# Two attention stages run as one pipeline of 64 groups, and a setup in a new order

## What was changed

TensorE, ScalarE, VectorE and GpSimd each run the groups of A and B as one sequence of 64: while the last groups of A are mixed and projected, the first of B are already projected and turned. The sequences at the borders (the first of A, the last of A, the first of B) are written out, and the others stay in loops. In the setup the loads come in another order (angles and the context early, the tokens later), the keys of both stages are made back to back ahead of the folds, on separate banks of PSUM, and the band mask of B is made sequence by sequence inside the groups of A.

```diff
# loads
+            load(int_ids[:, :, :], a["ids"], "d_ids")
+            load(angles[:, 0:32], a["freqs"], "d_ids")
+            load(inv_freq, a["inv_freq"], "d_ids")
+            load(wkv0, a["a_wkva"], "d_kv")
             load(x0T, a["xT"], "d_kv")
...
+            load(ctxT[:, :, :], a["ctxT"], "d_ctx")
+            load(wdq, a["b_wdq"], "d_ctx")
+            load(wkvc, a["b_wkvc"], "d_ctx")
+            load(wkr[0:RK, :], a["b_wkr"], "d_ctx")
+            load(wk_upT, a["a_wkbT"], "d_foldq")
             load(wq_nopeT, a["a_wqnT"], "d_foldq")
...
             load(w_out, a["a_wout"], "d_foldo")
-            load(ctxT[:, :, :], a["ctxT"], "d_ctx")
-            load(wdq, a["b_wdq"], "d_ctx")
-            load(wkvc, a["b_wkvc"], "d_ctx")
-            load(wkr[0:RK, :], a["b_wkr"], "d_ctx")
+            load(X[:, 0:NB, :], a["x"], "d_x")
             load(wuqT, a["b_wuqT"], "d_foldbq")
...
-            sp.wait_ge(sem("A_q"), at("A_q", NG * NB + 1))
+            sp.wait_ge(sem("A_q"), at("A_q", GROUPS))
# TensorE
+            def attend_both():
+                ops = [attend(st) for st in stages]
+                total = 2 * GROUPS
...
+                ops[0]["turn_x"](0)
+                run("queries", 0)
+                for i in range(total + 3):
+                    b, g = divmod(i % GROUPS, NG)
+                    if i < total:
+                        run("queries", i + 1)
+                        run("turn_q", i)
+                    if 2 <= i < total + 2:
+                        run("turn_p", i - 2)
+                    if 3 <= i:
+                        run("project", i - 3)
+                    if i < total:
+                        run("scores", i)
+                    if 2 <= i < total + 2:
+                        run("mix", i - 2)
+                    if i < GROUPS - NG and g == 1:
+                        ops[0]["turn_x"](b + 1)
+                    if GROUPS - NG <= i < total:
+                        ahead = b + 1 if i >= GROUPS else 0
+                        if g == 0:
+                            ops[1]["turn_x"](ahead)
+                        if g == 1:
+                            ops[1]["compress"](ahead)
             keys_values(stages[0])
+            keys_values(stages[1])
             pe.wait_ge(sem("d_const"), 16 * N_CONST)
             n = fold_queries(stages[0], 0)
             turn_keys0(stages[0])
             n = fold_output(stages[0], n)
-            pe.wait_ge(sem("fold_ev"), n)
-            keys_values(stages[1])
             n = fold_queries(stages[1], n)
...
-            attend(stages[0])
-            for n, count in (("lna", NB), ("ot", NB * NG), ("on", NB * NG), ("pt", NB * NG), ("exp", NB * NG),
-                             ("qt", NB * NG), ("qabs", NB * NG + 1), ("u", NB * NG + 1), ("xs", NB + 1)):
-                pe.wait_ge(sem("A_" + n), at("A_" + n, count))
-            attend(stages[1])
+            attend_both()
# ScalarE
+            act.wait_ge(sem("kvcT"), 1)
+            act.activation(kv_cT[0:RK, :], PS[0:RK, 4:6, :], ACT.Copy).then_inc(sem("kvcT"), 1)
             act.wait_ge(sem("ang"), 1)
             act.activation(sines[:, :], sines[:, :], ACT.Sin).then_inc(sem("trig"), 1)
...
+            sequence_act(0, 0, first=True)
+            with act.Fori(1, NB - 1) as b:
+                sequence_act(0, b)
+            sequence_act(0, NB - 1, leaving=True)
+            sequence_act(1, 0, entering=True)
+            with act.Fori(1, NB) as b:
+                sequence_act(1, b)
+            sequence_act(1, NB, last=True)
# VectorE (GpSimd and VectorE have the same borders as ScalarE)
-            dve.wait_ge(sem("d_ids"), 32)
-            dve.wait_ge(sem("d_const"), 16 * N_CONST)
+            dve.wait_ge(sem("d_ids"), 48)
...
+                    rope_tables()
                     dve.wait_ge(s("kvrs"), at(st.name + "_kvrs", 1))
...
+                def key_limits(b):
+                    here = float_ids[:, 2, bass.ds(b, 1)]
+                    ts(band[:, b, :], key_ids, here, -1e30, ALU.is_gt, ALU.mult)
+                    ts(z[:, 0:P], key_ids, here, -8.0, ALU.subtract, ALU.is_lt)
+                def key_mask(b):
+                    dve.scalar_tensor_tensor(band[:, b, :], z[:, 0:P], -1e30, band[:, b, :], ALU.mult, ALU.add)
...
-            for b in range(NB):
-                bb = band[:, b, :]
-                link(ts(bb, key_ids, float_ids[:, 2, b:b + 1], -1e30, ALU.is_gt, ALU.mult))
-                link(ts(z[:, 0:P], key_ids, float_ids[:, 2, b:b + 1], -8.0, ALU.subtract, ALU.is_lt))
-                link(dve.scalar_tensor_tensor(bb, z[:, 0:P], -1e30, bb, ALU.mult, ALU.add))
```

More of the change, by code:

```diff
@@ L53 @@
 EVENTS = {
-    "A": dict(ATTEND, xl=NB + 1, v=4 * NB, sm=GROUPS, kvp=1, kvt=1, kvr=2, kvc=2, kve=1),
-    "B": dict(ATTEND, v=2 * NB, sm=2 * GROUPS, kvp=1, kvt=1, kvr=2, kvc=2, kve=1),
+    "A": dict(ATTEND, xt=NB, xs=NB, xb=NB, q=GROUPS, qabs=GROUPS, u=GROUPS, rope=GROUPS, xl=NB, v=4 * NB, sm=GROUPS, kvp=1, kvt=1, kvr=2, kvc=2, kve=1),
+    "B": dict(ATTEND, v=2 * NB, sm=2 * GROUPS, kvp=1, kvt=1, kvr=2, kvc=1, kve=1),
     "C": dict(y=2 * NE, rs=2, ln=NB, tt=NB, lg=1, gt=1, gb=1, tT=4, gT=1, e=1, th=4, tl=4, t=NB, lgs=1, g=1, x=1),
@@ L371, in start_counts @@
                     eng.sem_inc(sem(f"{st}_{n}"), CREDIT)
-        N_CONST = 7
+        N_CONST = 6
         FOLDS = 4 + 4 + 2 + 4
@@ L379, in load @@
                 sp.dma_start(dst, src).then_inc(sem(s), 16)
+            load(int_ids[:, :, :], a["ids"], "d_ids")
+            load(angles[:, 0:32], a["freqs"], "d_ids")
+            load(inv_freq, a["inv_freq"], "d_ids")
+            load(wkv0, a["a_wkva"], "d_kv")
             load(x0T, a["xT"], "d_kv")
-            load(wkv0, a["a_wkva"], "d_kv")
             load(consts[:, :], a["consts"], "d_const")
             load(rope_x, a["rope_x"], "d_const")
-            load(inv_freq, a["inv_freq"], "d_const")
             load(gamma, a["gamma"].partition_broadcast(P), "d_const")
@@ L389, in _ @@
             load(gate_b, a["gate_b"].partition_broadcast(P), "d_const")
-            load(int_ids[:, :, :], a["ids"], "d_ids")
-            load(angles[:, 0:32], a["freqs"], "d_ids")
-            load(X[:, 0:NB, :], a["x"], "d_x")
+            load(ctxT[:, :, :], a["ctxT"], "d_ctx")
[3 more added lines that the diff above has]
+            load(wk_upT, a["a_wkbT"], "d_foldq")
             load(wq_nopeT, a["a_wqnT"], "d_foldq")
-            load(wk_upT, a["a_wkbT"], "d_foldq")
             for k in range(KD):
@@ L478, in keys_values @@
                     pe.wait_ge(sem("d_ctx"), 64)
-                    pe.wait_ge(sem("A_kvr"), at("A_kvr", 2))
                     for c in range(NC_):
@@ L486, in keys_values @@
                         for k in range(KD):
-                            mm(bank(b // 4, 4, DH)[:, b % 4, 0:RK], ctxT[:, k, b * P:(b + 1) * P], wkvc[:, k, :],
+                            mm(bank(6 + b // 4, 4, DH)[:, b % 4, 0:RK], ctxT[:, k, b * P:(b + 1) * P], wkvc[:, k, :],
                                start=k == 0, stop=k == KD - 1)
-                    pe.wait_ge(st.s("kvc"), at(st.name + "_kvc", 1))
+                    pe.wait_ge(sem("kvcT"), 2)
                     for b in range(NB):
-                        ins = mm(bank(b // 4, 4, DH)[:, b % 4, RK:DH], kv_cT[0:RK, b * P:(b + 1) * P], wkr[0:RK, :],
+                        ins = mm(bank(6 + b // 4, 4, DH)[:, b % 4, RK:DH], kv_cT[0:RK, b * P:(b + 1) * P], wkr[0:RK, :],
                                  start=True, stop=True)
@@ L505, in turn_keys0 @@
                 for b in range(NB):
-                    ins = tr(bank(2 + b // 4, 4, P)[:, b % 4, :], k_tok[:, b, :], ident)
+                    ins = tr(bank((6 if st.x else 0) + b // 4, 4, P)[:, b % 4, :], k_tok[:, b, :], ident)
                 ins.then_inc(st.s("kvt"), 1)
@@ L514, in fold_bank @@
                         pe.wait_ge(sem("fold_lo"), n - 3)
-                return 4 + n % 4
+                return 2 + n % 4
             def fold_queries(st, n):
@@ L590, in scores @@
                     pe.wait_ge(s("max"), at(st.name + "_max", n - 1))
-                    if not st.x:
+                    if not st.x or n < 2:
                         pe.wait_ge(s("exp"), at(st.name + "_exp", n - 1))
@@ L622, in project @@
                     ins.then_inc(s("y"), 1)
[L624 to L654, removed]
+                return dict(turn_x=turn_x, compress=compress, queries=queries, turn_q=turn_q, scores=scores,
+                            turn_p=turn_p, mix=mix, project=project)
@@ new lines, in attend_both, with run @@
+            def attend_both():
+                ops = [attend(st) for st in stages]
+                total = 2 * GROUPS
+                def run(what, i):
+                    which, n = divmod(min(i, total - 1), GROUPS)
+                    n += i - min(i, total - 1)
+                    b, g = divmod(n, NG)
+                    arguments = {"queries": (n, b, g), "turn_q": (n, g), "scores": (n, b, g), "turn_p": (n, g),
```

(194 more changed lines are left out.)

## The computation

```python
x = _layernorm(x + _L0_attn_ref(x, ...))             # stage A
x = _layernorm(x + _L0_xattn_ref(x, ctx, ids, ...))  # stage B
...                                                  # experts, state space, attention, feed-forward

# A: kv_c = layernorm(x @ Wkv_a[:, :64]); k_rope = rope(x @ Wkv_a[:, 64:])
#    scores = (q_nope . k_nope(kv_c) + rope(q_rope) . k_rope) * scale; softmax over the keys; @ Wout
# B: kv_c = ctx @ W_kvc; k_rope = rope(kv_c @ W_kr); q_c = x @ W_dq
#    good = (k_ids <= seg_id) & (k_ids >= seg_id - 8)
#    scores = where(good, scores, -1e30); softmax over the keys; @ W_o
```

## Baseline

| | us |
|---|---|
| median of three runs | 1454.25 (1452.76 to 1456.19) |
| the profiled execution's own time | 1455.01 |
| its span in the trace | 1453.2 |
| TensorE busy | 1321.7 (91%) |
| VectorE busy | 921.5 (63%) |
| ScalarE busy | 762.5 (52%) |
| GpSimd busy | 610.2 (42%) |

### Profiler output for the unedited kernel

One profiled execution on the slowest core, in us unless ns is written; L12 is line 12 of the kernel. 1 busy time (PEld: TensorE's weight loads), 2 busy tenths in 40 slices (PEclk: granted clock), 3 DMA queues, 4 the chain that ended last, 5 costly groups with the idle time before them and its releaser, 6 DMA issues. The chain is left out here.

```text
span 1453.2 us, 23280 instructions
## 1 busy us (share of the span) xinstructions
PE 1321.7 (91%) x6558; PEld 963.7 (66%) x6558; DVE 921.5 (63%) x1655; ACT 762.5 (52%) x1915; POOL 610.2 (42%) x581
## 2 busy tenths in 40 slices
PE   6899997999789999999759985997979999999797
PEld 5678884777568888888435543554536676667487
DVE  5355553777656666666479748975856666666422
ACT  2366563666633333333369827972645555555433
POOL 0243432444224554454069607951424444444322
PEclk7899997999969999999979998999989999999999
DMA  8200006000001111110020003020000000000000
GB/s 329 76 2 1 1 1 258 1 1 1 0 22 45 44 43 55 54 43 0 0 117 1 1 0 117 0 87 1 0 0 1 1 0 1 0 0 1 0 1 29
DMA packets 13892, 48.58 MB, mean 33 GB/s; under 512 B 4304, under 2 KB 5472, under 8 KB 11392
## 3 DMA queue, kind: packets, MB, share of 16 engines
q1 hardware_dynamic: 13824, 47.70, 9.1%
HBM read 46.58 MB, written 1.11 MB: 33 GB/s over the span
## 5 line engine op out<-in xcount | busy, mean ns | idle before, releaser
L1572 POOL TENSOR_TENSOR area_sb<-area_sb 128x512 f32<-128x512 f32 x128 | 162.0, 1293 | 108.4 <-DMA area_sb<-b_rows 97.9
L700 PE MATMUL PS<-parts_sb 128*128 128x512 f32 x768 | 187.5, 401 | 2.8 <-DVE X_sb L1956 2.8
L700 PEld LDWEIGHTS PS<-parts_sb 128*128 128x128 f32 x768 | 145.8, 193 | 35.1 <-DVE X_sb L1956 3.5
L2017 DVE TENSOR_TENSOR_SCAN area_sb<-PS,area_sb 128x512 f32<-128x512 f32 x128 | 153.0, 1221 | 14.1 <-POOL area_sb L1572 5.9
L1551 POOL TENSOR_TENSOR parts_sb<-area_sb,parts_sb 128x512 fp32r<-128x512 f32 x64 | 81.4, 1292 | 149.4 <-ACT parts_sb L1222 149.4
L814 PE MATMUL PS<-area_sb,consts_sb 128*128 128x512 f32 x256 | 132.0, 600 | 0.0
L806 PEld LDWEIGHTS PS<-consts_sb,area_sb 128*128 128x128 f32 x512 | 66.0, 146 | 95.5 <-issue 94.6
L1621 POOL TENSOR_TENSOR area_sb<-area_sb,small_sb 128x1024 f32<-128x1024 f32 x32 | 74.6, 2331 | 117.5 <-DVE small_sb L2103 116.7
L1501 POOL TENSOR_TENSOR area_sb<-area_sb 128x256 f32<-128x256 f32 x66 | 48.4, 734 | 167.9 <-DVE area_sb L1797 167.9
L1216 ACT ACTIVATE area_sb<-area_sb 128x512 f32<-128x512 f32 x64 | 40.4, 633 | 128.4 <-DVE area_sb L1921 128.4
L806 PE MATMUL PS<-consts_sb,area_sb 128*128 128x128 f32 x512 | 79.8, 281 | 29.1 <-DVE area_sb L2017 29.1
(11 more groups left out here) (305 smaller groups left out, 2957.8 us busy)
## 6 DMA issues: line engine op xcount, KB each, us to landing
area_sb<-w SPq DMA_DIRECT2D x16, 512.0 KB, 3.7
area_sb<-b_rows SPq DMA_DIRECT2D x8, 1024.0 KB, 5.6
area_sb<-w SPq DMA_DIRECT2D x16, 256.0 KB, 3.8
area_sb<-a_wqnT SPq DMA_DIRECT2D x1, 2048.0 KB, 12.1
area_sb<-a_wout SPq DMA_DIRECT2D x1, 2048.0 KB, 19.2
area_sb<-b_wo SPq DMA_DIRECT2D x1, 2048.0 KB, 13.3
area_sb<-e_wq SPq DMA_DIRECT2D x1, 2048.0 KB, 13.3
area_sb<-e_wo SPq DMA_DIRECT2D x1, 2048.0 KB, 19.0
```

What stands on the lines that cost most here:

```text
L700: ins = mm(PS[:, 2 * m + part, :], w[slot][:, kk, cols], t[:, kk, toks], start=kk == 0 and i == 0, stop=kk == KD - 1 and i == 2)
L1572: pool.tensor_tensor(drive[:, m, :], dtu[:, m, :], b_rep[s // 4][:, s % 4, :], ALU.mult)\
L2017: dve.tensor_tensor_scan(state[:, MD * (s % 2) + m, :], PS[:, 4 + i % 2, :], drive[:, m, :], 0.0, ALU.mult, ALU.add).then_inc(sem("D_h"), 1)
```

## Expected

TensorE was taken to set the pace in the two attention stages, idle only at the two places changed. 1454.25 - 20 - 9 + 0.5 = 1425.7 us; predicted 1425.5, 8 times in 10 between 1418 and 1434.

## Timing with the edit

Change in run time: -1.7%.

The kernel after takes 1430.72 us (median of four runs, 1428.63 to 1432.36) against 1455.22 us for the kernel before in the same comparison: a ratio of 0.9831, 95% interval 0.9812 to 0.985, so 21.8 to 27.4 us less. The profiled execution has a span of 1430.2 us, 23.0 us less than before. The forecast was 1425.5 us, 1418 to 1434: the direction and the range held, the gain came out some 4 us smaller than forecast.

What follows compares the result with a forecast made beforehand.

Steps and rivals of the forecast that it cites:

- The seam: Passage between the two attention stages: run as one pipeline, four groups take 17.2 us instead of 37.7, 20 us saved.
- The setup: Before the attention: context's keys moved into the early weight wait, attention starts at about 52 instead of 62.43; 9 us taken.
- The masks: Mask work moved from the setup into the first stage's groups on VectorE should hide behind TensorE; 0.5 us allowed.
- the first sentence of the argument: Whole kernel, one stream of stages on one core: time saved at a border is kept unless a later stage waits.

## Looking back

### Why the prediction was right, and where it missed

The kernel became faster by 24.5 us (1455.22 to 1430.72), and the main cause is the passage between the two attention stages: with the pipeline of 64 groups alone, in the old setup, it became faster by 20.8 us (ratio 0.9854, 0.9829 to 0.9879).

- The seam: the prediction let the four groups at the passage take four times 4.3 us instead of 37.7, 20 us saved. The trace after shows 17.67 instead of 37.67: 20.0. Right, in mechanism and size. The forecast said that the clock has a part in it and gave no size. With unread matmuls that kept TensorE from idling at the passage, and the stages still one after the other, the passage shrank by 5.2 us and the kernel by 4.1 (2.0 to 6.3). So roughly 5 us are the clock that falls when the pipeline drains and 15 are the drain and refill themselves. At this passage, before, the granted clock fell from 1.00 to 0.50 at about 229.8 us, within the 3.19 us for which TensorE waited in one piece (228.2 to 231.35), and was at full speed again from about 250.3 us, some 20 us later. The wait, then two stretches inside it (busy time and instructions of the five engines, granted clock, DMA share, GB/s), in the trace before:

  ```profile
  231.35 0.66 PE L555 MATMUL PS<-consts_sb,area_sb 128*128 128x128 f32 x2 [3.19 <-POOL area_sb L1481]
  ...
  228.20:229.80 1.60, 0.00 (x0) 0.00 (x0) 1.02 (x4) 0.43 (x2) 0.00 (x0) 1.00 1.06 426
  229.90:231.30 1.40, 0.00 (x0) 0.00 (x0) 0.41 (x1) 0.00 (x0) 0.40 (x1) 0.50 1.11 468
  ```

  The Trainium skill, in TensorE: Matmul & The Clock Gate, Part 1, says that the array falls to half rate after idling and gets its full rate back by sustained work; the rows of the passage agree, with 0.50 behind the idle time and 1.00 throughout once the waits were filled.
- The loads at the passage did not hold TensorE after the change. Right behind the last queries of stage A the next stages' weights come in. There TensorE was busy for 10.00 of 10.00 us (218 to 228 us) with the DMA engines at a share of 1.01.
- The setup, forecast at 9 us because the last large weight sets the start at about 52 us. The attention started at 52.55, and the second output fold (the product that makes stage B's output weight) waited 0.97 us for that weight. The weight landed at 48.2, later than the 46.6 forecast, and the fold took 3.67 us, not 4.7; the two misses mostly cancelled, which is luck. With the new setup alone the kernel became faster by 8.7 us (5.8 to 11.2). Right in mechanism, and in size partly by luck.
- The masks, expected to hide behind TensorE and allowed 0.5 us. Call the lead how much earlier a TensorE instruction starts than in the kernel before. It held at 8.72 to 8.74 us through the first 25 of A's 32 groups, so the masks hid there, and shrank by 0.74 us in the rest; with the new setup and masks and no pipeline by 0.43. The size is right to some tenths; that the loss comes from the masks is not shown.
- The step that failed is the first sentence of the argument: that time saved at a border is kept unless a later stage waits for something else. The lead was 27.65 us at the end of the second stage, within 1.1 us of the forecast 28.75, and 23.0 at the end of the span. The term missing in the sum is 4.65 us, lost in stages whose code did not change. In a second trace of the same kernel it was 2.1 us, and with the new setup alone, the pipeline alone or the filled waits alone 0.3 at most. So 2.5 us of the miss were one execution's, 2.3 of them a half clock for longer at the start of the state space stage (sixteen matmuls 9.43 us, 7.13 in the second trace). The other 2.1 us came twice: 1.0 us from a VectorE instruction of the later attention stage, behind the state space stage, that starts later once in each pass of a loop (idle before it 4.7 us in all, 3.7 in the other kernels), and 1.2 us from the first matmuls of the last stage, whose clock was 0.50 for 5.9 and 6.0 us instead of 3.6.
- The sums of the parts say the same by the times: 8.7 + 20.8 = 29.5 us for the parts alone, 24.5 and 26.5 us for both together in two comparisons.

What stays open is why the VectorE instruction starts late and why the clock comes back later there, in the kernel after and in none of the others. That a lost place goes with the position of the code or with the moment at which a stage begins was not tried. The Trainium skill, in Runtime: NRT & Kernel Launch, Instruction fetch mechanics, says that a taken branch to code outside an engine's current window makes it fetch instructions by DMA before it goes on. The traces don't show the VectorE instruction waiting for that: ahead of its first late start no packet moved on any DMA queue (1095 to 1103 us in the second trace, 1099 to 1107 in the first; one instruction packet came in the next 2 us, behind that start), and none moved around the second and third late starts (1134 to 1139 and 1168 to 1173 us in the second trace).

### What to carry to other kernels

Where two stages share a shape, compare the time of the first few groups behind the border with as many groups at pace: the difference is the price of the border, and here one pipeline across it got nearly all of it back (20.0 us of 20.6, with four groups at 4.27). Filling the waits alone gave back only the clock's part, a quarter. When a time saved early is counted to the end, allow a few microseconds for unchanged stages that come out otherwise, and take a second trace of the same kernel before explaining them.

### What was not expected of the hardware

TensorE's clock also fell while its rows show no idle time. In the setup after, two stretches, the context keys' last part and the first query fold (the column behind the five engines is the granted clock):

```profile
19.40:25.10 5.70, 5.70 (x49) 5.50 (x48) 0.50 (x5) 5.40 (x5) 0.00 (x0) 1.00 1.02 419
25.10:37.20 12.10, 12.10 (x66) 12.08 (x66) 3.98 (x7) 3.06 (x7) 0.00 (x0) 0.58 1.04 371
```

From 28 to 37 us it was 0.50, with matmuls back to back ahead of it from 15.90. The second trace of the same kernel has it too (0.50 from 27 to 39 us, TensorE busy for 12.00 of 12.00 us). The 64 small matmuls of that fold took 12.09 us. It probably cost nothing here, since TensorE still waited 0.97 us for the last weight further on; that was not tried. The Trainium skill, in TensorE: Matmul & The Clock Gate, Part 1, has the rate follow how busy the array has been; by the busy time of these rows, whose ends are modelled, that does not hold here, and the rows decide.
